# The opening of a four-layer graph kernel: statistics by groups, logit terms between chunks, another order of loads

## The diff under test

SyncE issues the first stream chunks between the quarters of x and the first loads of the second input. ScalarE's four raw loads are issued after the scaling of row blocks 2 to 5. The statistics of x are finished in four groups of eight tiles, with one power each. The logit terms of block c come after chunk c of block 0, for all eight, and the f1 terms are products with one column, straight into columns of bank 7; the pick and the reduction on DVE are gone. The copy of the folded vectors goes from DVE to ACT. The masks of raw chunks 0 and 1 come after chunks 3 and 4. The copy of block 0's result waits for no f1 term; the degree products of block 0 wait for all of them.

```diff
@@ -288,8 +288,8 @@
 
         @block.sync
         def _(sp):
-            for i in range(4):
-                sp.dma_start(X[:, 8 * i:8 * i + 8, :], x_rows[:, 8 * i:8 * i + 8, :]).then_inc(x_ld[i], 16)
+            def load_x(i):
+                sp.dma_start(X[:, GT * i:GT * (i + 1), :], x_rows[:, GT * i:GT * (i + 1), :]).then_inc(x_ld[i], 16)
 
             def load_inl(b):
                 sp.dma_start(inl[b % 4], inlT_v[:, :, b * BW:(b + 1) * BW]).then_inc(inl_in[b % 4], 16)
...
@@ -308,16 +308,24 @@
                 sp.wait_ge(used[0], n + 1)
                 sp.wait_ge(deg_add, b * DADDS + 2 * c + 1)
 
-            for b in range(4):
-                load_inl(b)
-            for n in range(STREAMS):
-                load_stream(n)
-            for b in range(4, NB):
-                sp.wait_ge(f1_mm, b - 3)
-                load_inl(b)
+            load_x(0)
+            load_x(1)
+            load_stream(0)
+            load_x(2)
+            load_inl(0)
+            load_stream(1)
+            load_x(3)
+            load_inl(1)
+            load_stream(2)
+            load_inl(2)
+            load_stream(3)
+            load_inl(3)
             for n in range(STREAMS, NB * NC):
                 stream_slot_free(n - STREAMS)
                 load_stream(n)
+                if n < NB:
+                    sp.wait_ge(f1_mm, n - 3)
+                    load_inl(n)
                 if n == NC + STREAMS:
                     sp.wait_ge(f2_ok, NB)
                     sp.dma_start(f2_row.unsqueeze(0), f2_bc[0:1, :]).then_inc(f2_moved, 16)
...
@@ -363,19 +371,21 @@
                 mm = nc.tensor.matmul(bank(6)[:, 2 * e * P:2 * (e + 1) * P], Wf[:, e * P:(e + 1) * P], wf_rep,
                                       start=True, stop=True)
             mm.then_inc(s_vmm, 1)
-            pe.wait_ge(s_v, 1)
 
             def logit_terms(b):
                 pe.wait_ge(inl_in[b % 4], 16 * (b // 4 + 1))
                 if b:
                     pe.wait_ge(f2_ok, b)
+                else:
+                    pe.wait_ge(s_v, 1)
                 for e in range(2):
                     mm = nc.tensor.matmul(bank(6), v_rep[:, e, 0, :], inl[b % 4][:, e, :], start=e == 0, stop=e == 1)
                 mm.then_inc(f2_mm, 1)
-                if b:
-                    pe.wait_ge(f1_pick, b)
-                for e in range(2):
-                    mm = nc.tensor.matmul(bank(7), v_rep[:, e, 1, :], inl[b % 4][:, e, :], start=e == 0, stop=e == 1)
+                for k in range(BT):
+                    for e in range(2):
+                        mm = nc.tensor.matmul(bank(7)[:, b * BT + k:b * BT + k + 1],
+                                              inl[b % 4][:, e, k * P:(k + 1) * P], v_rep[:, e, 1, 0:1],
+                                              start=e == 0, stop=e == 1)
                 mm.then_inc(f1_mm, 1)
 
             def turn_first(b):
...
@@ -473,7 +483,7 @@
                 if b:
                     pe.wait_ge(g_ok[0], b)
                 else:
-                    pe.wait_ge(f1_pick, NB)
+                    pe.wait_ge(f1_ok, 1)
                 for k in range(BT):
                     mm = nc.tensor.matmul(epi01[:, k:k + 1], dsum[:, k * P:(k + 1) * P], one_c, start=True, stop=True)
                 mm.then_inc(deg_mm, 1)
...
@@ -487,8 +497,6 @@
                     pe.wait_ge(x_new[1], i)
                 turn_result(1, i)
 
-            for b in range(4):
-                logit_terms(b)
             pe.wait_ge(par_in, 12 * 16)
             turn_first(0)
             turn_first(1)
...
@@ -500,8 +508,7 @@
                 stream_chunk(0, c)
                 if c + AHEAD < NC:
                     first_table(c + AHEAD)
-                if c >= 4:
-                    logit_terms(c)
+                logit_terms(c)
 
             for b in range(1, NB):
                 for c in range(NC):
...
@@ -670,13 +677,10 @@
                 act.dma_start(raw_of(k).rearrange("p (t i) -> p t i", t=CT),
                               adjT_v[:, CT * c:CT * (c + 1), i * BW:(i + 1) * BW]).then_inc(raw_in[k % RAWS], 16)
 
-            for k in range(RAWS):
-                load_raw(k)
-
             act.wait_ge(consts, 3)
-            act.wait_ge(s_rstd, 1)
 
             def rows0(b):
+                act.wait_ge(s_rstd, b * BT // GT + 1)
                 if b >= 2:
                     act.wait_ge(s_turned, b - 1)
                 for k in range(BT):
...
@@ -691,9 +695,13 @@
 
             rows0(0)
             rows0(1)
+            act.wait_ge(s_vmm, 1)
+            nc.scalar.activation(v_rep, bank(6).rearrange("p (e w d) -> p e w d", e=2, w=2), ACT.Copy).then_inc(s_v, 1)
             for b in range(2, NB):
                 turned0(b - 2)
                 rows0(b)
+                if b - 2 < RAWS:
+                    load_raw(b - 2)
             turned0(NB - 2)
             turned0(NB - 1)
 
...
@@ -722,8 +730,6 @@
                 act.wait_ge(used[0], b * NC + NC)
                 if b:
                     act.wait_ge(g_mm[0], b)
-                else:
-                    act.wait_ge(f1_sum, NB)
                 nc.scalar.activation(yT[:, :], bank(0), ACT.Relu, bias=b0_c).then_inc(acc_copied[0], 1)
 
             def inverse(k):
...
@@ -918,32 +924,33 @@
         def _(dve):
 
             def first_stats(i):
+                g = slice(GT * i, GT * (i + 1))
                 dve.wait_ge(x_ld[i], 16)
-                for t in range(8 * i, 8 * i + 8):
+                for t in range(GT * i, GT * (i + 1)):
                     op = nc.vector.bn_stats(st0[:, t, :], X[:, t, :])
                 op.then_inc(s_bn, 1)
+                dve.wait_ge(s_bn, i + 1)
+                nc.vector.tensor_tensor(mean0[:, g], st0[:, g, 1], st0[:, g, 4], ALU.add).then_inc(s_stat, 1)
+                nc.vector.tensor_tensor(tmp0[:, g], st0[:, g, 1], st0[:, g, 4], ALU.subtract).then_inc(s_stat, 1)
+                nc.vector.tensor_tensor(var0[:, g], st0[:, g, 2], st0[:, g, 5], ALU.add).then_inc(s_stat, 1)
+                dve.wait_ge(s_stat, 7 * i + 3)
+                nc.vector.tensor_scalar(mean0[:, g], mean0[:, g], -0.5, None, ALU.mult).then_inc(s_stat, 1)
+                nc.vector.scalar_tensor_tensor(tmp0[:, g], tmp0[:, g], 0.25, tmp0[:, g],
+                                               ALU.mult, ALU.mult).then_inc(s_stat, 1)
+                dve.wait_ge(s_stat, 7 * i + 5)
+                nc.vector.scalar_tensor_tensor(var0[:, g], var0[:, g], 1.0 / P, tmp0[:, g],
+                                               ALU.mult, ALU.add).then_inc(s_stat, 1)
+                dve.wait_ge(s_stat, 7 * i + 6)
+                nc.vector.tensor_scalar(var0[:, g], var0[:, g], EPS, None, ALU.add).then_inc(s_stat, 1)
 
             first_stats(0)
-            first_stats(1)
             dve.wait_ge(consts, 3)
             dve.wait_ge(par_f, 3 * 16)
             nc.vector.tensor_scalar(wf_rep[:, 0:P], ident[:, :], 0.0, wf2_c, ALU.mult, ALU.add).then_inc(wf_ok, 1)
             nc.vector.tensor_scalar(wf_rep[:, P:2 * P], ident[:, :], 0.0, wf1_c, ALU.mult, ALU.add).then_inc(wf_ok, 1)
+            first_stats(1)
             first_stats(2)
             first_stats(3)
-            dve.wait_ge(s_bn, 4)
-            nc.vector.tensor_tensor(mean0, st0[:, :, 1], st0[:, :, 4], ALU.add).then_inc(s_stat, 1)
-            nc.vector.tensor_tensor(tmp0, st0[:, :, 1], st0[:, :, 4], ALU.subtract).then_inc(s_stat, 1)
-            nc.vector.tensor_tensor(var0, st0[:, :, 2], st0[:, :, 5], ALU.add).then_inc(s_stat, 1)
-            dve.wait_ge(s_stat, 3)
-            nc.vector.tensor_scalar(mean0, mean0, -0.5, None, ALU.mult).then_inc(s_stat, 1)
-            nc.vector.scalar_tensor_tensor(tmp0, tmp0, 0.25, tmp0, ALU.mult, ALU.mult).then_inc(s_stat, 1)
-            dve.wait_ge(s_stat, 5)
-            nc.vector.scalar_tensor_tensor(var0, var0, 1.0 / P, tmp0, ALU.mult, ALU.add).then_inc(s_stat, 1)
-            dve.wait_ge(s_stat, 6)
-            nc.vector.tensor_scalar(var0, var0, EPS, None, ALU.add).then_inc(s_stat, 1)
-            dve.wait_ge(s_vmm, 1)
-            nc.vector.tensor_copy(v_rep, bank(6).rearrange("p (e w d) -> p e w d", e=2, w=2)).then_inc(s_v, 1)
             dve.wait_ge(par_in, 12 * 16)
             nc.vector.reciprocal(imu_c, mu_c).then_inc(dconst, 1)
             nc.vector.tensor_tensor(sg2_c, sg_c, sg_c, ALU.mult).then_inc(dconst, 1)
...
@@ -961,13 +968,6 @@
             def logit_terms(b):
                 dve.wait_ge(f2_mm, b + 1)
                 nc.vector.tensor_scalar(block_cols(f2_bc, b), bank(6), bf2_c, None, ALU.add).then_inc(f2_ok, 1)
-                dve.wait_ge(f1_mm, b + 1)
-                if b:
-                    dve.wait_ge(f1_sum, b)
-                nc.vector.tensor_tensor(yT_k, bank(7).rearrange("p (k d) -> p k d", d=P),
-                                        ident[:, :].unsqueeze(1).broadcast_to([P, BT, P]), ALU.mult).then_inc(f1_pick, 1)
-                dve.wait_ge(f1_pick, b + 1)
```

(31 more changed lines are left out.)

## The computation

```python
h = jnp.maximum(_layernorm(x, axis=-1), 0.0)
x = x + relu(concat([h, adj @ h]) @ W.T + b)                # layer 0
...                                                         # layer 1: kernel of adj below 0.5, times a table
in_fts = inlayer2 @ W1.T                                    # layer 2: depends on inputs alone
f1 = in_fts @ w2 + b2
f2 = in_fts @ w3 + b3
logits = adj * (f1[:, None] + f2[None, :])
...
```

## Where the time went without the edit

| | |
|---|---|
| median of 3 runs | 1926.73 us (1924.85 to 1930.29) |
| profiled execution | 1927.06 us, span 1925.4 us |
| PE busy | 1694.9 us (88%) |
| DVE busy | 1321.7 us (69%) |
| ACT busy | 1011.3 us (53%) |
| POOL busy | 300.1 us (16%) |
| PE busy in 0 to 40 us | 14.8 us |
| granted TensorE clock, 10 to 25, 25 to 35, 40 to 100 us | 1.00, 0.52 and 0.50, 1.00 |

### One profiled run, no edit

One profiled execution on the slowest core, in us unless ns is written; L12 is line 12 of the kernel. 1 busy time (PEld: TensorE's weight loads), 2 busy tenths in 40 slices (PEclk: granted clock), 3 DMA queues, 4 the chain that ended last, 5 costly groups with the idle time before them and its releaser, 6 DMA issues.

```text
span 1925.4 us, 16307 instructions
## 1 busy us (share of the span) xinstructions
PE 1694.9 (88%) x5636; PEld 947.7 (49%) x5636; DVE 1321.7 (69%) x1259; ACT 1011.3 (53%) x809; POOL 300.1 (16%) x235
## 2 busy tenths in 40 slices
PE   4988999888874859888878899999899999989998
PEld 2534444444432448777767864444444444334443
DVE  4688666787876699999999912122279999933322
ACT  1588776877896677988888830000044544410000
POOL 1000000000200211111111103000001011037770
PEclk8989999999987889988999899999999999999999
DMA  9588777776662134334434349888700000069994
GB/s 307 184 273 318 240 241 260 262 262 230 218 227 89 44 131 173 139 137 144 173 132 180 137 161 313 283 279 270 233 0 0 11 0 11 11 223 359 357 366 145
DMA packets 158569, 362.06 MB, mean 188 GB/s; under 512 B 8481, under 2 KB 17569, under 8 KB 154289
## 3 DMA queue, kind: packets, MB, share of 16 engines
q1 hardware_dynamic: 112466, 276.86, 41.8%
q10 hardware_dynamic: 40176, 69.74, 10.7%
q0 software_dynamic: 5872, 14.75, 2.3%
HBM read 355.01 MB, written 6.31 MB: 188 GB/s over the span
## 4 chain that ended last, share of the span: by engine, by line
PE 51%; DVE 19%; ACT 14%; issue 13%; DMA 1%; POOL 1%; ACTq 1%; DVEq 0%; POOLq 0%
PE ps L434 22%; PE ps L421 9%; DVE work L1195 7%; PE ps L408 7%; ACT adj_ring L784 4%; PE ps L545 4%; PE ps L553 4%; DVE work_small L1012 2%; DVE work L1197 2%; ACT work_small L780 2%; ACT work L794 2%; DVE work L1043 2%; ACT work L738 2%; ACT work L780 1%; DVE adj_ring L1118 1%
## 5 line engine op out<-in xcount | busy, mean ns | idle before, releaser
L631 PE MATMUL ps<-work 128*128 128x512 f32 x512 | 267.4, 604 | 10.7 <-ACT work L862 4.8
L408 PE MATMUL ps<-adj_ring,table_a 128*128 128x512 f32 x512 | 241.3, 619 | 4.1 <-DMA adj_ring<-in_adjT 4.1
L434 PE MATMUL ps<-adj_ring,table_a 128*128 128x512 f32 x512 | 224.8, 600 | 7.0 <-ACT table_a L875 5.0
L553 PE MATMUL ps<-work,table_a 128*128 128x256 f32 x1024 | 227.9, 381 | 2.9 <-ACT table_a L706 2.9
L434 PE MATMUL ps<-adj_ring,table_b 128*128 128x512 f32 x512 | 223.5, 593 | 1.6 <-POOL work L1295 1.6
L545 PE MATMUL ps<-ident,adj_ring 128*128 128x128 f32 x1024 | 148.5, 307 | 78.8 <-ACT adj_ring L784 44.3
L553 PEld LDWEIGHTS ps<-work,table_a 128*128 128x128 f32 x1024 | 193.4, 191 | 28.5 <-ACT table_a L706 3.1
L421 PE MATMUL ps<-work,table_b 128*128 128x512 f32 x432 | 204.5, 623 | 1.4 <-DVE table_b L1025 1.4
L862 ACT ACTIVATE work<-ps 128x2048 f32<-128x2048 f32 x64 | 119.6, 1877 | 159.2 <-DVE work L1197 111.1
L545 PEld LDWEIGHTS ps<-ident,adj_ring 128*128 128x128 f32 x1024 | 133.4, 159 | 94.0 <-ACT adj_ring L784 47.0
L1265 POOL TENSOR_TENSOR small<-small,columns 128x4 f32<-128x4 f32 x16 | 56.0, 3501 | 693.8 <-DVE small L994 693.8
(11 more groups left out here) (162 smaller groups left out, 2066.8 us busy)
## 6 DMA issues: line engine op xcount, KB each, us to landing
adj_ring<-in_adjT SPq DMA_DIRECT2D x192, 1024.0 KB, 5.4
adj_ring<-in_adjT ACTq DMA_DIRECT2D x64, 1024.0 KB, 6.4
adj_ring<-in_adj SPq DMA_DIRECT2D x32, 2048.0 KB, 7.7
work<-in_inlT SPq DMA_DIRECT2D x8, 512.0 KB, 9.5
x_feat<-in_x SPq DMA_DIRECT2D x4, 512.0 KB, 7.7
f_bc<-f_row SPq DMA_DIRECT2D x1, 2048.0 KB
table_plain<-h_stage POOLq DMA_DIRECT2D x8, 256.0 KB, 4.0
table_a<-table_plain POOLq DMA_DIRECT2D x1, 2048.0 KB, 13.5
```

What stands on the lines that cost most here:

```text
L408: mm = nc.tensor.matmul(bank(0), Ga[:, CT * c + k, :], A[:, n % STREAMS, k * BW:(k + 1) * BW], start=False, stop=c == NC - 1 and k == CT - 1)
L434: mm = nc.tensor.matmul(acc(b), G[:, CT * c + k, :], src(c, k), start=(c == 0 and k == 0), stop=(c == NC - 1 and k == CT - 1))
L553: mm = nc.tensor.matmul(acc(g, h * 256, 256), Ga[:, j, :], src[:, j - NT // 2 * part, :], start=j == 0, stop=j == NT - 1)
L631: nc.tensor.matmul(bank(j), z_st[u], zT[:, j * BW:(j + 1) * BW], start=True, stop=False)
```

## A guess before measuring

The prediction took the kernel to be bound by order, not work, where the change acts. Block 1's degree sums at 90 instead of 113.5 us gain 23 us, less about 2 for TensorE's half clock: 1906 us, range 1900 to 1914.

## Timing with the edit

Faster: a run takes 0.81% less time than it did.

The changed kernel took 1910.68 us (median of 4 runs, 1909.34 to 1913.14) against 1925.79 us before (4 runs). The ratio is 0.9919 with a 95% interval of 0.9899 to 0.9939: 15 us faster. The 15 us carry about 4 us of uncertainty either way; the two profiled executions lie 17.3 us apart (1909.79 against 1927.06).

What follows compares the result with a forecast made beforehand.

Steps and rivals of the forecast that it cites:

- The kernel is bound there by order: Opening before block 0's stream: the second raw chunk, free only at 30.2 us, is masked before any logit term.
- Block 0 then takes 63 us: Block 0 on TensorE: eight chunks at 6.85 us plus six times 1.34 for table and turning, ending near 85.
- The vector engine keeps up without pick and reduction: Block 0's chunks: without pick and reduction the vector engine needs 5 to 8 us per chunk.
- From block 1 on the gain stays: From block 1's degree sums, at 90 instead of 113.5 us, the work is the same; little slack can swallow 23 us.
- the stream starts at 22 to 23, plus 2 for half clock: Opening: turning, copying, table product and copying take about 3 us from 18.9; TensorE's half clock after idling costs about 2.
- The parameters' landing sets the start: Opening of block 0: parameters landing at 18.9 us decide the stream's start, near 22 to 23 instead of 51.3.
- The grouped statistics let the row scales start earlier: Opening, statistics of x: grouped, they let row scales start before the single 5.46 us power could.

## Afterwards

### Why the prediction was right in its time, and where it missed

The main cause of the measured 15 us is that TensorE no longer waits for the vector engine, in two places ahead of block 1. The waits were 10.4 us, for logit terms that stood behind two masks in the vector engine's list, and 4.7 us, for the last f1 term to be picked and reduced. Moving the two masks alone brought 13.0 us in the kernel before (1914.69 us, ratio 0.9930). Taking the pick and reduction back into the changed kernel brought the 4.7 us wait back and cost 7.4 us by the medians, about 5 by the ratios (0.9946 against 0.9919). The two overlap with the rest of the change, so they do not add up to the sum. By the times alone it is not shown that the rest adds to the masks: the intervals of the ratios overlap (0.9913 to 0.9947 against 0.9899 to 0.9939); by the traces block 1's first degree sum comes 17.7 us earlier with the whole change and 11.7 with the masks. Of the 17.7 us, 12.0 are TensorE's idle time and 5.6, by difference, half speed that followed it.

- *The kernel is bound there by order: the second mask, waiting for its raw chunk until 30.2 us, holds the logit terms.* Right in the main. Moved behind chunks 3 and 4, the masks let the second block of terms start at 24.6 us instead of 33.4, and the time fell by 13.0 us to 1914.69. That the four raw loads were issued ahead of the stream's was misread, though: the two queues began to issue side by side, at 10.50 and 10.57 us.
- *Block 0 then takes 63 us, since the terms move and do not vanish.* Right: 62.9 us from the first chunk at 27.59 to the end of the last logit terms at 90.52. Eight one-column products took 1.68 us, where 1.7 was said and the spread ones took 1.72: on TensorE they save nothing.
- *The vector engine keeps up without pick and reduction.* Right, and closer than it sounded: it was busy 15.13 of the last 15.52 us before block 1, and with pick and reduction back TensorE waited 4.7 us at the start of block 1.
- *From block 1 on the gain stays.* Right: 17.7 us at the first degree sum, 17.3 at that of block 7 and in the span. The medians of the times differ by 15.1.
- *From the parameters' landing at 18.9 us, turning, copying, a table and copying take about 3 us, so the stream starts at 22 to 23, plus 2 for half clock.* This is the step that was mis-sized. TensorE took up the first turning, once the parameters were there, at 20.45 us, 1.5 later than 18.9, and from there to the first chunk it took 7.1 us, not 5. TensorE's list has eight turnings, two tables and four turnings ahead of block 0's first product, not one of each: 5.6 us, to 26.01. With only the masks moved the same list took 4.7 us (34.68 to 39.41), of which 1.1 were waits for ScalarE, so some 3.6 of work; the other 2 are half speed, as forecast (eight turnings in 1.97 us against 1.04). The last 1.6 us, block 0's product with the rows of x and a wait of 0.6 us for a table, were in no term: the prediction counted the start from that product (51.3 us in the kernel before, where the first chunk starts at 52.19), but its 63 us begin with the chunk. The degree sums came at 95.8 instead of the 92 that the terms give with the 2 us for the clock, and these 3.8 us are most of the distance between 1906 and 1910.7.
- *The parameters' landing sets the start.* Right but for 0.6 us. The last quarter of x, taken up at 23.1 us, held the first chunk by the 0.6 us wait: with the quarters loaded before the stream chunks it was there at 14.0 us and the wait was gone, but the two tables ran 0.6 us longer and the chunk started 0.3 us earlier. Why the parameters came 1.5 us later is open. The new order of loads need not be the reason: with only the masks moved, and the loads in the old order, they were taken up at 20.41 us, by the line below.

```profile
20.41 0.16 DVE L948 RECIPROCAL columns<-columns 128x1 f32<-128x1 f32 x1 [4.11 <-DMA w_sb<-in_w]
```

- *The grouped statistics let the row scales start earlier than the single power of 5.46 us could.* Right for the changed kernel, though the old order was no loss where it stood. With one group of statistics in the changed kernel the time was 1924.36 us, with the raw loads in their old place 1921.59: 13.7 and 10.9 us lost by the medians. Both are needed by the new order itself, since the quarters of x now arrive between stream chunks and TensorE has nothing else to do. In the old order, with the masks moved, 13 us were gained without either.

TensorE's clock is the part to read with care. The kernel before was granted 0.52 and 0.50 of the clock (1.2 of 2.4 GHz) from 25 to 35 us. TensorE sat idle until 33.35, and its next spread products took 3.75 us instead of 1.72. The Trainium skill, "TensorE: Matmul & The Clock Gate", section "What's actually happening", says that the throttled state is the default and that activity releases it; the trace agrees as to the changed kernel's opening, whose first turnings after a wait ran at half speed (1.97 us for eight) and whose first chunk at full (3.67 us). Another trace does not agree: with the masks moved and one-column products in the kernel before, TensorE was busy without a gap from 16.33 us and stayed at half speed until 49. In both stretches the granted clock reads 1.00 all the same. The same page, section "Seeing it yourself", warns that such clock events have been seen to be unreliable; the durations here bear that warning out.

These two edits alone gave 1910.9 to 1912.9 us in three of seven runs and 1922.1 to 1924.9 in four; the profiled one is of the latter. With the spread products of the opening put ahead of the one-column ones all four runs took 1912.85 to 1916.15 us, and TensorE was granted 0.50 while it was busy with one-column products alone. So one thing that the rest of the change can add is that the one-column products stand between chunks, where a block's took 1.68 us at full clock; that place was not tried alone. Whether the rest adds anything else stays open; the three short runs of the two edits, which would show it, have no trace.

### What to carry to other kernels

Read from the trace which instruction in an engine's in-order list holds back work that needs nothing of it: here two masks, waiting for loads, stood ahead of operations of 0.7 us that TensorE waited for, and moving two lines gave 13 us where the whole change gave 15. Follow such a gain to the point where the work is the same again (block 1's first degree sum), since the start of a stage tells little when work is moved into it. When several edits are made at once, take some back one by one: some of them pay only for what others cost.

### What was not expected of the hardware

- TensorE can run at half speed while the granted clock reads 1.00: with the masks moved and one-column products in the kernel before, four records of spread products took 3.76 us between 23 and 27 us and 1.88 later. Durations are the safer sign.
- A TensorE that is busy all the time can be granted half its clock: 0.50 from 30 to 37.5 us, on 128x1 products with a weight load each (4.00 of 4.00 us busy from 30 to 34), with all spread products of the opening put ahead of the one-column ones.
- POOL's power took 1.64 us on 128x8 and 5.46 us on 128x32. On 128x4 it took 3.50 us in a loop over the blocks and 1.53 us in straight code, while in another loop 128x32 took 5.43 us, no more than in straight code. No run isolates why.
